# GpSimd takes every fifth group of nodes in the gating block of a graph network kernel

## The chip, the cores and the metric

The kernel runs on one core of one Trainium2 chip. A core has five engines that work side by side: TensorE (PE in the rows, with its weight loads as PEld), VectorE (DVE), ScalarE (ACT), GpSimd (POOL) and SyncE (SP), which here only issues transfers. The metric is the device time of one execution in microseconds, and the median over several runs is what counts. The profile is of one execution.

## What is computed

The reference is one layer of a graph network over 6250 nodes with 256 features each: a layer norm, a graph convolution over 100000 edges plus a linear attention, and then a second layer norm followed by a mixture of four experts whose scores come from an attention over 131072 edges. The part that matters here is the end of it:

```python
topk_s, topk_i = jax.lax.top_k(scores, TOP_K)
w = jax.nn.softmax(topk_s, axis=-1)
out = jnp.zeros_like(x)
for ei in range(NUM_EXPERTS):
    g = jnp.where(topk_i == ei, w, 0.0).sum(-1)
    hh = jax.nn.gelu(x @ W1[ei] + b1[ei], approximate=False)
    out = out + g[..., None] * (hh @ W2[ei] + b2[ei])
return out
```

and the caller adds this to x. Each node so gets x plus the sum over four experts of its gate times that expert's output row.

## The kernel before

The 6250 nodes lie as 128 partitions by 49 windows (`W`), 256 float32 features each, in the tile `X`. A "group of nodes" of the title is one such window, 128 nodes. The expert outputs are called y. For one window they are 4 x 256 numbers per partition, `Y` = 1024 numbers, 512 KB in all. They are worked out while the attention over the edges still gathers its rows, and stored to memory outside the core (`y_rest`, `y_last`), since they don't fit beside the rest.

The last block of the kernel turns the attention's state into gates and applies them. It starts when the attention ends. VectorE works out `gates` for all windows in some forty steps (lines 1847 to 1899) and signals `gates_ok`. Then the 49 windows are gated, and two parties share them by parity:

- VectorE takes the 25 even windows, two at a time (line 1906). For each expert it issues one operation per window, X = y times gate + X on 128 x 256, so a pair of windows costs eight operations. `link_on` puts a semaphore wait behind each couple of operations, because the next one reads what this one wrote.
- ScalarE and TensorE take the 24 odd windows. ScalarE multiplies each of the four y blocks by its gate (line 1820, tile `gy`), TensorE adds X and the four products in PSUM with an identity matrix (lines 1831 and 1834, tile `xp`), and ScalarE copies the sum back to X (line 1812, `take`). The copy of a window stands behind the four products of the next.

GpSimd has no work in this block. SyncE's queue feeds it and empties it, in the order of the windows. y lies in a ring of `RING_Y` = 27 places. 19 are loaded during the attention, two at the start of the last block, and six after `turned_back_ok`, when VectorE has left the room that they lie in. Then, window by window, SyncE waits until window w and all before it are done (`wait_done`), loads y for window w + 27 into the place that is free now, and after every seventh window stores those seven windows of X to the output. Loads beyond the ring are signalled in batches of five. The block ends with the last store.

Of the kernel before, what the change touches and what calls it, by code (L numbers as in the profile page):

```python
# [27 lines left out]
ALU = mybir.AluOpType  # L28
# [64 lines left out]
T_OF, T_NEXT, T_LAST, T_END = 0, SPREAD * P, SPREAD * P + P, SPREAD * P + 2 * P  # L93


def link_on(eng, sem):

    n = [0]

    def link(*steps):  # L100
        for s in steps:
            s.then_inc(sem, 1)
            n[0] += 1
        eng.wait_ge(sem, n[0])

    return link


def build(nc, x, src, dst, gat_edges, gnn_w, wq, wk_t, wv_t, wo_t, bo, lnkv, gat_w, att, gat_vec,
# [4 lines left out]
    def sb(name, shape, dt=F32):  # L114
        return stack[-1].enter_context(nc.sbuf_tensor(name, shape, dt))
# [7 lines left out]
    def sems(*names):  # L123
        return [sem(n) for n in names]
# [21 lines left out]


    tick = [lambda us: None]
    x_again = nc.dram_tensor("x_again", [NODES, D], F32).ap()
    y_last = nc.dram_tensor("y_last", [P, EXPERTS * D], F32).ap()  # L150
    y_rest = nc.dram_tensor("y_rest", [PAIRS, P, 2 * EXPERTS * D], F32).ap()
# [459 lines left out]
    with top:  # L611
# [97 lines left out]
        with nc.Block() as block:  # L709
            @block.vector  # L710
            def _(dve):
                link = link_on(dve, sort_s)
                dve.wait_ge(c_in, 16)

                def between():
                    dve.wait_ge(root_ok, 1)
                    link(dve.reciprocal(rinv[:, :], root[:, :]))
                    dve.sem_inc(rinv_ok, 1)
                sort_vector(dve, link, te, between)
# [93 lines left out]
        src_ps, spot_ps = (pb(n, [P, SPREAD + 1, P])[:, 0:SPREAD, :] for n in ("src_ps", "spot_ps"))  # L813
        next_ps, start_ps = win_ps[:, 0:W], win_ps[0:W, 64:65]
        tile_ps = win_ps[:, P:P + 2 * SPREAD].rearrange("p (k c) -> p k c", c=2)
        place_in, h_even, h_odd, h_out, step2 = sems("place_loaded", "h_even_scaled", "h_odd_scaled", "h_stored", "degree_step")

        with nc.Block() as block:
            @block.sync
# [21 lines left out]

            @block.vector
            def _(dve):
                link = link_on(dve, step2)
                keys = te["keys_sorted"].bitcast(I32)
                link(dve.tensor_scalar(sample_i[:, :], keys[:, ::256], ID_BITS, 0xFFFF, ALU.logical_shift_right,
                                       ALU.bitwise_and))
                link(dve.tensor_copy(sample_f[:, :], sample_i[:, :]))
                dve.wait_ge(filled, 3)
                samples_vector(dve, link, te)  # L850
                bounds_vector(dve, link, te)
                dve.sem_inc(te["first_known"], 1)
                dve.wait_ge(te["next_known"], 1)
                link(dve.tensor_copy(win_i[:, 0:1], start_ps), dve.tensor_tensor(deg[:, :], next_ps, first[:, 0:W], ALU.subtract))
                link(dve.tensor_scalar(win_i[:, 1:2], win_i[:, 0:1], 4, COPIES - 1, ALU.logical_shift_right, ALU.bitwise_and),
                     dve.tensor_scalar(win_i[:, 2:3], win_i[:, 0:1], 7, None, ALU.logical_shift_right),
                     dve.tensor_scalar(row_f[:, 0:W], deg[:, :], 1.0, None, ALU.max))
                dve.sem_inc(dis_in, 1)
                link(dve.tensor_copy(win_f[:, :], win_i[:, 1:3]))
                dve.sem_inc(te["win_known"], 1)  # L860
                dve.wait_ge(te["win_spread"], 1)
                link(dve.tensor_tensor(tile_at[:, :], tile_ps[:, :, 1], cst[:, C_JUMP:C_BASE], ALU.add),
                     dve.tensor_scalar(tile_copy[:, :], tile_ps[:, :, 0], float(COPY_ROWS), None, ALU.mult))
                lists_rows(dve, link, te)
                dis_vector(dve, link)
                for g in range(0, W // GROUP, 2):
                    gs = slice(g * GROUP, (g + 1) * GROUP)
                    dve.tensor_tensor(X[:, gs, :], X[:, gs, :], dis[:, gs].unsqueeze(2).to_broadcast([P, GROUP, D]),
                                      ALU.mult).then_inc(h_even, 1)
                link(dve.tensor_copy(over_i[:, 0, :], first[0:1, :]))  # L870
                link(dve.tensor_scalar(over_i[:, 1, :], over_i[:, 0, :], 4, None, ALU.logical_shift_right))
                link(dve.tensor_copy(over_f[:, 0, :], over_i[:, 1, 0:W]))
                link(dve.scalar_tensor_tensor(over_f[:, 0, :], over_f[:, 0, :], -16.0, first[0:1, 1:SLOTS], ALU.mult, ALU.add))
                link(dve.tensor_reduce(passes_f[:, 0:1], over_f[:, 0, :], AX.X, ALU.max))
                link(dve.tensor_scalar(passes_f[:, 0:1], passes_f[:, 0:1], 1.0 / (TPW * P), 0.5 - 0.5 / (TPW * P), ALU.mult, ALU.add))
                link(dve.tensor_scalar(passes_f[:, 0:1], passes_f[:, 0:1], MAGIC, None, ALU.add))
                link(dve.tensor_scalar(passes_f[:, 0:1], passes_f[:, 0:1], MAGIC, 1.0, ALU.subtract, ALU.max))
                link(dve.tensor_copy(passes_i[:, :], passes_f[:, 0:1]))
                lists_split(dve, link, te)
                lists_place(dve, link, te, idx_i[:, :], spot[:, :])  # L880
# [125 lines left out]
        def room(space):  # L1006
# [41 lines left out]
        mp = kvp[0][:, 0:D]  # L1048
        tp = [kvp[i][:, 0:D].rearrange("p (c q) -> p c q", c=2) for i in (1, 2)]
        landed = [sem(f"g_landed{c}") for c in range(ROWS // 2)]  # L1050
        (summed, squared, onehot, added, mix_s, w_in, centred, product, kv_sq, var_ok, root_ok, kv_ok, kv_used, bd_ok, bw_mm,
         bw_ok, m_mm, mx_ok, mid, room_free) = sems(
            "g_summed", "g_squared", "g_onehot", "g_added", "list2_step", "mix_loaded", "kv_centred", "kv_product",
            "kv_squared", "kv_var", "kv_root", "kv_ready", "kv_used", "bd_ready", "bw_product", "bw_ready", "m_product",
            "mx_ready", "mix_step", "room_free")
        (w2_in, xm, x_pre, var2_ok, root2_ok, rinv_ok, normed, turned, moved, h16, tab_ok, tab_out, own_in) = sems(
# [22 lines left out]
        with nc.Block() as block:  # L1079
            @block.vector  # L1080
            def _(dve):
                link = link_on(dve, mix_s)
                sums, now, limit = [0], [0.0], [0]

                def add_sum():
# [661 lines left out]
        gy = sb("gy", [P, 2, EXPERTS, D])  # L1747
        xp = [pb(f"xp{i}", [P, D]) for i in range(2)]

        def wait_done(eng, evens, odds):  # L1750

            for signal, count in ((even_done, evens), (odd_done, odds)):
                if count:
                    eng.wait_ge(signal, count)
        EARLY_Y = PREFETCH
        y_buf += [kept[:, 0:Y], tile_lists[:, 0:Y]]
        READY_Y = len(y_buf)
        y_buf += [gate_tmp[:, i * Y:(i + 1) * Y] for i in range(5)] + [flat(raw[:, :, :])[:, 0:Y]]
        RING_Y = len(y_buf)
# [15 lines left out]
        with nc.Block() as block:  # L1775
            @block.sync
            def _(sp):
                for w in range(EARLY_Y, READY_Y):
                    load_y(sp, w, RING_Y, y_soon)
                sp.wait_ge(turned_back_ok, 1)  # L1780
                for w in range(READY_Y, RING_Y):
                    load_y(sp, w, RING_Y, y_late)
                outs = 0
                for w in range(W):
                    wait_done(sp, w // 2 + 1, (w + 1) // 2)
                    if w + RING_Y < W:
                        load_y(sp, w + RING_Y, RING_Y, y_more[w // BATCH])
                    if w % GROUP == GROUP - 1:
                        g = w // GROUP
                        s, last = slice(g * GROUP, (g + 1) * GROUP), min(LAST, (g + 1) * GROUP)  # L1790
                        ov = out[0:FULL * W, :].rearrange("(p w) d -> p w d", w=W)
                        for p0, p1 in ((0, EVEN), (EVEN, FULL)):
                            sp.dma_start(ov[p0:p1, s, :], X[p0:p1, s, :]).then_inc(stored, 16)
                            outs += 1
                        if last > g * GROUP:
                            sp.dma_start(out[FULL * W + g * GROUP:FULL * W + last, :].unsqueeze(0),
                                         X[FULL:P, g * GROUP:last, :]).then_inc(stored, 16)
                            outs += 1
                sp.wait_ge(stored, 16 * outs)
# [3 lines left out]
            def _(act):  # L1803
# [5 lines left out]

                def take(k):  # L1810
                    act.wait_ge(added, k + 1)
                    act.activation(X[:, 2 * k + 1, :], xp[k % 2][:, :], ACT.Copy).then_inc(odd_done, 1)

                for k in range(W // 2):
                    w = 2 * k + 1
                    y_landed(act, w)
                    if k >= 2:
                        act.wait_ge(added, k - 1)
# [2 lines left out]
                                       scale=gates[:, w, e_:e_ + 1]).then_inc(scaled, 1)  # L1821
                    if k:
                        take(k - 1)
                take(W // 2 - 1)

            @block.tensor
            def _(pe):
                for k in range(W // 2):
                    if k >= 2:
                        pe.wait_ge(odd_done, k - 1)  # L1830
                    pe.matmul(xp[k % 2][:, :], ident, X[:, 2 * k + 1, :], start=True, stop=False)  # L1831
                    for e_ in range(EXPERTS):
                        pe.wait_ge(scaled, k * EXPERTS + e_ + 1)
                        mm = pe.matmul(xp[k % 2][:, :], ident, gy[:, k % 2, e_, :], start=False, stop=e_ == EXPERTS - 1)  # L1834
# [3 lines left out]
            def _(dve):  # L1838
# [59 lines left out]
                     dve.tensor_tensor(is_top[:, :, :], is_top[:, :, :], each(best[:, 1, :]), ALU.mult))  # L1898
                link(dve.tensor_tensor(gates[:, :, :], gates[:, :, :], is_top[:, :, :], ALU.add))
                dve.sem_inc(gates_ok, 1)  # L1900
                for w in range(0, W, 4):
                    pair = [v for v in (w, w + 2) if v < W]
                    for v in pair:
                        y_landed(dve, v)
                    for e_ in range(EXPERTS):
# [84 lines left out]
```

## Time and profile before

| | us |
|---|---|
| median of 3 runs | 2734.39 |
| lowest and highest | 2733.64, 2736.58 |
| the profiled execution, device time | 2741.97 |
| its span in the trace | 2740.2 |

The page of the profile gives busy time for each engine and a picture of the span in forty slices. The following digits are tenths of a slice, and a slice is 68.5 us, so the last block is the last digit and part of the one before.

```profile
## 1 busy us (share of the span) xinstructions
PE 1680.7 (61%) x6320; PEld 1268.4 (46%) x6320; DVE 1346.4 (49%) x3338; ACT 1010.0 (37%) x2407; POOL 1780.4 (65%) x1810
...
DVE  8998836665999597313210032333333333332347
...
POOL 1000647777777777777777777777777777777730
```

GpSimd is the busiest engine over the whole, with row gathers, and it is idle in the last slice. The shares over the whole say nothing of the last block, where other engines work. That block has to be read from its own stretch, from the end of the attention at 2645 us to the end at 2740 us.

### The profile page before, as it was taken

The numbers are of one execution on the slowest core, as the hardware profiler recorded it, in microseconds if no ns is written. First come the engines' busy times: TensorE is split into PE (matmuls) and PEld (weight loads), VectorE is DVE, ScalarE is ACT, GpSimd is POOL, SyncE is SP. The second block draws the span as 40 slices with busy tenths as digits, with TensorE's granted clock in tenths as the row PEclk, the third lists the DMA queues.
The fourth block names the chain that finished last, engine by engine and source line by source line (L and its number), as shares of the span: only waits on it lengthen the run. The fifth ranks groups of instructions, "written<-read, shape, count | busy, mean of one in ns | idle before, by whom it ended". The sixth has DMA issues, their size and how long they took to land. (4 is left out here: it accounts for less than half of the span.)

```text
span 2740.2 us, 25364 instructions
## 1 busy us (share of the span) xinstructions
PE 1680.7 (61%) x6320; PEld 1268.4 (46%) x6320; DVE 1346.4 (49%) x3338; ACT 1010.0 (37%) x2407; POOL 1780.4 (65%) x1810
## 2 busy tenths in 40 slices
PE   0520038787676650267767767888788877788007
PEld 0420025555443440145645456766667666677006
DVE  8998836665999597313210032333333333332347
ACT  6620025454333330134544322444434443444106
POOL 1000647777777777777777777777777777777730
PEclk9965559999556585589986679999999999999558
DMA  6001353343334585433333311111111111111408
GB/s 207 0 8 60 129 178 114 114 115 117 109 112 117 161 271 154 107 102 98 101 103 106 104 32 43 35 34 42 42 42 42 27 42 42 42 42 42 164 22 309
DMA packets 105325, 255.51 MB, mean 93 GB/s; under 512 B 34542, under 2 KB 53784, under 8 KB 102042
## 3 DMA queue, kind: packets, MB, share of 16 engines
q0 software_dynamic: 72464, 135.26, 19.5%
q1 hardware_dynamic: 30224, 111.35, 11.2%
q10 hardware_dynamic: 2554, 7.97, 1.0%
q8 instruction: 30, 0.49, 0.1%
q14 instruction: 53, 0.43, 0.1%
HBM read 189.52 MB, written 68.19 MB: 94 GB/s over the span
## 5 line engine op out<-in xcount | busy, mean ns | idle before, releaser
L1449 POOL DMA_INDIRECT a_rows<-tab_gat,a_stage x760 | 729.7, 960 | 237.8 <-issue 231.1
L1238 POOL DMA_INDIRECT row_buf<-tab_gnn,tile_lists x557 | 557.5, 1001 | 186.5 <-issue 167.0
L1421 PE MATMUL sum_ps<-row_buf,Dr 128*128 128x256 f32 x1114 | 420.2, 512 | 308.3 <-DMA row_buf<-tab_gnn,tile_lists 307.4
L1640 PE MATMUL yp<-room 128*128 128x256 f32 x1568 | 415.5, 428 | 178.5 <-ACT room L1663 178.5
L1421 PEld LDWEIGHTS sum_ps<-row_buf,Dr 128*128 128x128 f32 x1114 | 251.5, 249 | 447.8 <-DMA row_buf<-tab_gnn,tile_lists 275.5
L1640 PEld LDWEIGHTS yp<-room 128*128 128x128 f32 x1568 | 336.6, 218 | 252.3 <-ACT room L1663 185.5
L1269 ACT ACTIVATE Dr<-cst,tile_lists 128x128 f32<-128x128 f32 x833 | 254.4, 387 | 538.3 <-PE sum_ps L1421 519.2
L1630 PE MATMUL hid<-XT,room 128*128 (+2 forms) x1600 | 352.7, 376 | 11.5 <-PEq L1079 11.5
L1238 POOL DMA_INDIRECT room<-tab_gnn,tile_lists x276 | 277.9, 1007 | 87.3 <-issue 72.9
L1630 PEld LDWEIGHTS hid<-XT,room 128*128 128x128 f32 x1600 | 300.6, 191 | 51.9 <-issue 11.6
L1475 DVE TENSOR_TENSOR a_e<-a_rows,kept 128x20 f32<-128x20 f32 x152 | 29.6, 195 | 526.8 <-DMA a_rows<-tab_gat,a_stage 519.6
L1421 PE MATMUL sum_ps<-room,Dr 128*128 128x256 f32 x552 | 208.6, 513 | 99.3 <-DMA room<-tab_gnn,tile_lists 95.6
L557 ACT ACTIVATE a_stage<-idxa 128x5 int32 x156 | 32.2, 207 | 526.4 <-DMA a_rows<-tab_gat,a_stage 440.4
L230 DVE TENSOR_TENSOR room<-room 128x512 f32<-128x512 f32 x300 | 207.6, 692 | 10.1
L231 DVE TENSOR_TENSOR room<-room 128x512 f32<-128x512 f32 x300 | 205.4, 685 | 0.0
L1421 PEld LDWEIGHTS sum_ps<-room,Dr 128*128 128x128 f32 x552 | 126.4, 250 | 167.0 <-DMA room<-tab_gnn,tile_lists 97.5
L1663 ACT ACTIVATE room<-hid,b_sb 128x256 f32<-128x256 f32 (+1 forms) x400 | 156.2, 476 | 71.5 <-PE hid L1630 70.7
L334 POOL DMA_INDIRECT room<-dst_rowse,row_i x30 | 28.8, 961 | 187.0 <-DVEq L324 178.5
L1091 DVE SCALAR_TENSOR_TENSOR X<-sum_ps,dis,X 128x256 f32<-128x256 f32 x49 | 23.6, 482 | 253.0 <-PE sum_ps L1421 251.7
L1272 ACT ACTIVATE Dr<-Dr,ones 128x1024 f32<-128x1024 f32 (+1 forms) x105 | 119.8, 1141 | 3.4
L1342 PE MATMUL kvp<-room,XT 128*128 128x512 f32 x196 | 97.5, 622 | 0.0
L1698 DVE TENSOR_TENSOR y_sb<-yp,raw 128x512 f32<-128x512 f32 (+1 forms) x100 | 65.8, 678 | 61.7 <-PE yp L1640 51.3
(330 smaller groups left out, 2107.0 us busy)
## 6 DMA issues: line engine op xcount, KB each, us to landing
y_rest<-y_sb SPq DMA_DIRECT2D x24, 1024.0 KB, 3.9
src_rowsa<-room SPq DMA_DIRECT2D x32, 512.0 KB
XT<-y_rest SPq DMA_DIRECT2D x24, 512.0 KB, 10.1
a_rows<-tab_gat,a_stage POOLq DMA_INDIRECT x760, 2.4
room<-y_rest SPq DMA_DIRECT2D x19, 512.0 KB, 14.9
row_buf<-tab_gnn,tile_lists POOLq DMA_INDIRECT x557, 2.8
tab_gnn<-X SPq DMA_DIRECT2D x7, 896.0 KB, 7.3
x_again<-in_x SPq DMA_DIRECT2D x1, 6250.0 KB, 38.9
```

Of the source, the lines that this page charges most:

```text
L230: link(dve.tensor_tensor(vb[:, :, 0, :], lo, hi, ALU.min), dve.tensor_tensor(to, lo, hi, ALU.max))
L231: dve.tensor_tensor(to, lo, hi, ALU.max))
L1238: pool.indirect_dma_start(rows[t % ROWS], None, tab_gnn, row_index(idx_i, t)).then_inc(landed[t % ROWS // 2], 16)
L1269: act.activation(Dr[:, t % (2 * BATCH_D), :], iota, ACT.Square, bias=spot[:, t:t + 1]).then_inc(squared, 1)
L1272: act.activation(d, d, ACT.Relu, bias=ones[:, 0:1], scale=-4.0).then_inc(onehot, 1)
L1342: mm = pe.matmul(kvp[b][:, :], XT[:, c, w * P:(w + 1) * P], wkv[:, c, :], start=(c == 0), stop=(c == 1))
L1421: pe.matmul(ps[w % 3], Dr[:, t % (2 * BATCH_D), :], rows[t % ROWS], start=(j == 0), stop=(j == TPW - 1)).then_inc(summed, 1)
L1449: pool.indirect_dma_start(rows[:, q, r, :], None, tab_gat, row_index(stage[:, q, :], r)).then_inc(landed[q], 16)
L1630: mm = pe.matmul(hid[bank][:, f % 2, 0:cols], w1_sb[:, e_, c, f * P:(f + 1) * P], XT[:, c, ds(first_col, cols)], start=(c == 0), stop=(c = ...
L1640: mm = pe.matmul(yp[e_][:, v, :], hh[:, e_, k, v * P:(v + 1) * P], w2_sb[:, e_, k, :], start=(k == 0), stop=(k == FT - 1))
L1663: act.activation(hh[:, e_, f, 0:cols], hid[e_ % 2 * 2 + f // 2][:, f % 2, 0:cols], ACT.Gelu, bias=b1_sb[:, e_, f:f + 1]).then_inc(gelu_ok, 1)
L1698: dve.tensor_tensor(y_sb[:, 0:wins, e_, :], yp[e_][:, 0:wins, :], b2_sb[:, e_, :].unsqueeze(1).to_broadcast([P, wins, D]), ALU.add).then_i ...
```

## The change

In the last block the 49 windows are divided among three parties in place of two. GpSimd takes every window w with w mod 5 = 3, ten in all (3, 8, ... 48). The other 39 are dealt alternately: 20 to VectorE, 19 to ScalarE with TensorE. For one window GpSimd does four operations: the product of y (128 x 1024) with its gates, a sum of 512 numbers per partition that folds four blocks to two, and two sums of 256 into X. Each waits for the one before it. `wait_done` on SyncE now waits for three counts. One more place joins the ring of y, the tile `idxa` of the attention's plan, which is loaded at the start of the block. Two semaphores of GpSimd's are new. Three old ones (`degree_step`, `list2_step` and the sort's) are merged into one count that runs on, which moves no instruction.

```diff
@@ the last block @@
+        of_pool = [w for w in range(W) if w % 5 == 3]
+        others = [w for w in range(W) if w % 5 != 3]
+        of_vector, of_scalar = others[0::2], others[1::2]
+        pool_step, pool_done = sems("pool_gating_step", "pool_windows_done")
+        parts = sb("parts", [P, EXPERTS, D])
+
+        def wait_done(eng, w):
 
-            for signal, count in ((even_done, evens), (odd_done, odds)):
+            for signal, of in ((even_done, of_vector), (odd_done, of_scalar), (pool_done, of_pool)):
+                count = sum(v <= w for v in of)
                 if count:
                     eng.wait_ge(signal, count)
         EARLY_Y = PREFETCH
-        y_buf += [kept[:, 0:Y], tile_lists[:, 0:Y]]
+        y_buf += [kept[:, 0:Y], tile_lists[:, 0:Y], flat(ta["idx"][:, :, :])[:, 0:Y]]
         READY_Y = len(y_buf)
@@ scalar @@
-                for k in range(W // 2):
-                    w = 2 * k + 1
+                for k, w in enumerate(of_scalar):
                     y_landed(act, w)
@@ new @@
+            @block.gpsimd
+            def _(pool):
+                link = link_on(pool, pool_step)
+                pool.wait_ge(gates_ok, 1)
+                for w in of_pool:
+                    y_landed(pool, w)
+                    link(pool.tensor_tensor(parts[:, :, :], y_buf[w % RING_Y].rearrange("p (e d) -> p e d", e=EXPERTS),
+                                            gates[:, w, :].unsqueeze(2).to_broadcast([P, EXPERTS, D]), ALU.mult))
+                    link(pool.tensor_tensor(parts[:, 0:2, :], parts[:, 0:2, :], parts[:, 2:4, :], ALU.add))
+                    link(pool.tensor_tensor(X[:, w, :], X[:, w, :], parts[:, 0, :], ALU.add))
+                    link(pool.tensor_tensor(X[:, w, :], X[:, w, :], parts[:, 1, :], ALU.add))
+                    pool.sem_inc(pool_done, 1)
@@ vector @@
-                for w in range(0, W, 4):
-                    pair = [v for v in (w, w + 2) if v < W]
+                for k in range(0, len(of_vector), 2):
+                    pair = of_vector[k:k + 2]
```

GpSimd's queue at the end of the program. Before, it closes the attention's passes and has nothing in the last block:

```order
L1541 REGISTER_ALU
L1541 COMPARE_AND_BRANCH
L543 UNCONDITIONAL_BRANCH
L517 REGISTER_ALU [waits barrier_Pool_Activation_PE_DVE_SP_gather]
L517 COMPARE_AND_BRANCH
L1776 UNCONDITIONAL_BRANCH
```

Now, the same end and the first two of its ten windows (`parts` is the new tile for the products, `XT` and `room` hold places of the ring, `pool_gating_step` is the count on which each step waits for the one before):

```order
L1784 UNCONDITIONAL_BRANCH
L1833 UNCONDITIONAL_BRANCH
L1839 ISA
L1839 TENSOR_TENSOR parts<-XT,gates 128x1024 [waits y_loaded,gates_ready]
L1841 TENSOR_TENSOR parts<-parts 128x512 [waits pool_gating_step]
L1842 TENSOR_TENSOR X<-X,parts 128x256 [waits pool_gating_step]
L1843 TENSOR_TENSOR X<-X,parts 128x256 [waits pool_gating_step]
L1839 TENSOR_TENSOR parts<-XT,gates 128x1024 [waits pool_gating_step,y_loaded]
L1841 TENSOR_TENSOR parts<-parts 128x512 [waits pool_gating_step]
L1842 TENSOR_TENSOR X<-X,parts 128x256 [waits pool_gating_step]
L1843 TENSOR_TENSOR X<-X,parts 128x256 [waits pool_gating_step]
```

Forty operations stand there that were not there, and one ISA, a configuration of GpSimd, ahead of the wait for the gates.

SyncE's queue at the start of the last block, before:

```order
L1596 DMA kept<-y_rest 128x1024
L1596 DMA tile_lists<-y_rest 128x1024
L1596 DMA room<-y_rest 128x1024 [waits gates_turned_back]
L1596 DMA room<-y_rest 128x1024 x4
L1596 DMA raw<-y_rest 128x1024
L1596 DMA XT<-y_rest 128x1024 [waits even_windows_done]
L1596 DMA XT<-y_rest 128x1024 [waits odd_windows_done,even_windows_done] x6
```

and now:

```order
L1597 DMA kept<-y_rest 128x1024
L1597 DMA tile_lists<-y_rest 128x1024
L1597 DMA idxa<-y_rest 128x1024
L1597 DMA room<-y_rest 128x1024 [waits gates_turned_back]
L1597 DMA room<-y_rest 128x1024 x4
L1597 DMA raw<-y_rest 128x1024
L1597 DMA XT<-y_rest 128x1024 [waits even_windows_done]
L1597 DMA XT<-y_rest 128x1024 [waits odd_windows_done,even_windows_done] x2
L1597 DMA XT<-y_rest 128x1024 [waits pool_windows_done,odd_windows_done,even_windows_done] x4
```

One load has moved ahead of the wait for `gates_turned_back`, and from the fourth load behind the gating on, every load and store waits for GpSimd's windows as well.

## Rows read from the trace of the kernel before

**Rows 1.** Busy time by stretch: gates, gating, last store; columns in the second line.
```profile
core 0: us, PE busy (x) PEld busy (x) DVE busy (x) ACT busy (x) POOL busy (x), PEclk, DMA share, GB/s
2645.60:2680.90 35.30, 1.21 (x2) 0.49 (x2) 30.77 (x44) 3.06 (x4) 0.00 (x0) 0.50 0.16 51
2680.90:2735.00 54.10, 53.08 (x238) 46.19 (x238) 44.22 (x100) 47.48 (x120) 0.00 (x0) 0.97 0.92 361
2735.00:2740.20 5.20, 0.00 (x0) 0.00 (x0) 0.00 (x0) 0.00 (x0) 0.00 (x0) 0.89 0.53 175
```

**Rows 2.** Timeline of ScalarE: start, duration (us), operation; first windows and the last.
```profile
2680.91 3.30 ACT L1820 ACTIVATE gy<-XT,gates 128x256 f32<-128x256 f32 x8 [13.98 <-DVEq L1900]
2684.94 0.38 ACT L1812 ACTIVATE X<-xp 128x256 f32<-128x256 f32 x1 [0.73 <-PE xp L1834]
...
2687.10 0.38 ACT L1812 ACTIVATE X<-xp 128x256 f32<-128x256 f32 x1 [0.18 <-PE xp L1834]
...
2734.58 0.38 ACT L1812 ACTIVATE X<-xp 128x256 f32<-128x256 f32 x1 [1.77 <-PE xp L1834]
```

**Rows 3.** Timeline of VectorE, same columns: two linked steps, first pairs, the last.
```profile
2658.29 0.98 DVE L1861 TENSOR_TENSOR raw<-raw,vec 128x784 f32<-128x784 f32 x1
2659.30 0.98 DVE L1862 TENSOR_TENSOR raw<-raw,vec 128x784 f32<-128x784 f32 x1
...
2681.05 3.63 DVE L1906 SCALAR_TENSOR_TENSOR X<-XT,gates,X 128x256 f32<-128x256 f32 x8 [0.24 <-DVE gates L1899]
2684.91 3.63 DVE L1906 SCALAR_TENSOR_TENSOR X<-XT,gates,X 128x256 f32<-128x256 f32 x8 [0.22 <-DVE X L1906]
...
2727.54 2.05 DVE L1906 SCALAR_TENSOR_TENSOR X<-room,gates,X 128x256 f32<-128x256 f32 x4 [0.15 <-DVE X L1906]
```

**Rows 4.** Timeline of SyncE's queue: issues of the last block.
```profile
2677.55 2.31 SPq L1596 DMA_DIRECT2D room<-y_rest  x5
...
2684.77 5.75 SPq L1596 DMA_DIRECT2D XT<-y_rest  x7
...
2710.22 0.35 SPq L1596 DMA_DIRECT2D room<-y_last  x1
```

**Rows 5.** DMA view from 2676 us: bandwidth in forty slices, and SyncE's queue.
```profile
GB/s 0 129 313 229 371 358 345 378 416 424 421 416 424 431 408 406 406 401 426 425 403 399 416 418 421 421 434 398 424 422 393 185 89 304 195 0 62 300 199 0
...
q1 hardware_dynamic: 5146, 21.08, 84.4%
```

**Rows 6.** GpSimd's groups by shape: count, busy us, mean ns, idle before.
```profile
L736 POOL MEMSET X<- 32x12544 f32 x1 | 10.5, 10547 | 0.3 <-POOLq L1981 0.3
...
L744 POOL TENSOR_TENSOR shift<-ssum,rinv 128x49 f32<-128x49 f32 x1 | 0.3, 291 | 81.7 <-DVEq L718 81.7
...
L1981 POOL MEMSET const-bfloat16-1.0<- 128x1 bf16 x1 | 0.1, 102 | 0.0
```

**Rows 7.** Timeline from 0 us: VectorE's first operations beside GpSimd's memsets.
```profile
0.73 10.55 POOL L736 MEMSET X<- 32x12544 f32 x1 [0.29 <-POOLq L1981]
...
10.78 1.05 DVE L563 CAST room<-room 128x1024 f32<-128x1024 int32 x1 [5.00 <-DMA room<-in_dst]
```

**Rows 8.** Timeline from 90 us: GpSimd's one two-operand operation beside VectorE.
```profile
94.59 0.47 DVE L717 RECIPROCAL rinv<-root 128x49 f32<-128x49 f32 x1
95.20 0.29 POOL L744 TENSOR_TENSOR shift<-ssum,rinv 128x49 f32<-128x49 f32 x1 [81.70 <-DVEq L718]
95.20 0.83 DVE L245 TENSOR_SCALAR room<-room,cst 128x1024 f32<-128x1024 f32 x1
```

**Rows 9.** VectorE's groups by shape, same columns as Rows 6.
```profile
L275 DVE CAST room<-room 128x1024 f32<-128x1024 int32 x2 | 1.3, 696 | 0.0
...
L255 DVE TENSOR_SCALAR room<-room,cst 128x1024 f32<-128x1024 f32 x6 | 4.5, 753 | 0.2
...
L230 DVE TENSOR_TENSOR room<-room 128x512 f32<-128x512 f32 x300 | 207.6, 692 | 10.1
...
L1190 DVE TENSOR_TENSOR X<-X,kvp 128x256 f32<-128x256 f32 x49 | 20.6, 421 | 130.7 <-PE kvp L1372 129.9 <-DVE room L1181 0.7 <-DVE room L1204 0.2
```

**Rows 10.** Timeline of GpSimd behind its one change of configuration.
```profile
1117.68 0.52 POOL L488 PARTITION_ALL_REDUCE most<-lefta  x1 [5.79 <-issue]
```

## What was predicted

> **What bounds the kernel now.** I read the stretches of the last block first, then the timelines of its parties, then the transfers. The block falls in three [rows 1]. From 2645.6 to 2680.9 us VectorE alone works out the gates. From 2680.9 to 2735.0 us the windows are gated, and the reader is to see that GpSimd does nothing there while PE is busy for 53.08 us, ScalarE for 47.48 and VectorE for 44.22 of the 54.10. From 2735.0 to 2740.2 us only the last store runs, 5.2 us.
>
> Of the two parties the one of ScalarE and PE ends last. Its copies of X are 2687.10 - 2684.94 = 2.16 us apart and the 24th ends at 2734.58 + 0.38 = 2734.96 us [rows 2]. VectorE needs 2684.91 - 2681.05 = 3.86 us for a pair of windows, 1.93 for one, and is through at 2727.54 + 2.05 = 2729.6 us [rows 3]. The transfers are the third limit. From about 2690 to 2727 us they run at 400 to 430 GB/s almost without a gap, and SyncE's queue moves 21.08 MB in all behind 2676 us [rows 5]. The last y is issued at 2710.22 us [rows 4]. So three things lie within some ten microseconds of each other, and a party with free hands can take work off the first two only.
>
> **The change part by part.** The sums are made against the profiled execution, whose span is 2740.2 us. The median of the runs is 2734.39, so I add each difference to that.
>
> *ScalarE and PE* keep 19 of 24 windows: 5 x 2.16 = 10.8 us less, last copy at 2724.2 us. *VectorE* keeps 20 of 25, ten pairs: 10 x 3.86 = 38.6 us, through at 2719.7 us if nobody is in its way. Both would so give about 10 us, if the third party is ready in time.
>
> *GpSimd's window.* The trace has one operation of this kind on GpSimd, the product of 128 x 49 in 0.291 us, and a memset of 12544 numbers per partition in 10.547 us, which is 0.84 ns each. The shortest memsets take 0.10 us [rows 6]. A window has 1024 + 512 + 256 + 256 = 2048 results in four operations. The low end takes the memset's pace: 2048 x 0.84 ns + 4 x 0.10 = 2.1 us. The high end charges all of the product of 49 above 0.10 us to its numbers: 0.19 us / 49 = 3.9 ns, 8.0 + 0.4 = 8.4 us. In between, a result needs two reads and a write where the memset has one write. If the three follow each other an element costs 3 x 0.84 = 2.5 ns, if the write hides behind the reads 1.7. I take the middle, 2.1 ns, which leaves 0.291 - 49 x 2.1 ns = 0.19 us for the start of an operation. I take it because it is nearest to the only row of this kind. A window is then 2048 x 2.1 ns + 4 x 0.19 = 5.06 us, and with four waits on its own count of 0.03 us, as between two linked steps of VectorE (2659.30 - 2658.29 - 0.98) [rows 3], 5.2 us. Ten windows are 52 us. By 1.7 and 2.5 ns they would be 44 and 60 us.
>
> The Trainium skill (GPSIMD Engine Reference, section Elementwise — side-by-side cycle accounting) gives 4497 ns for a sum of 2048 numbers per partition; with three more starts the window would be about 5.1 us and the sum below a microsecond shorter, an estimate.
>
> *So GpSimd becomes the last.* Alone it would end at 2680.9 + 52 = 2732.9 us, two microseconds ahead of what ScalarE did before, not ten. ScalarE's gain and VectorE's stay covered behind it, since window 48, the last, is GpSimd's own, and the last store waits for it.
>
> *GpSimd and VectorE at once.* This is the term that decides. In the block before GpSimd is idle, so no row shows the two together there. Two places elsewhere do. A cast of 128 x 1024 on VectorE takes 1.05 us while GpSimd's memset has 0.50 us still to run [rows 7], and 0.696 us alone: 0.36 us lost of 0.50 [rows 9]. And a scalar operation of 128 x 1024 that starts with GpSimd's product at 95.20 us takes 0.83 us where its like takes 0.753 [rows 8, 9]. So the two do keep each other from something. VectorE's gating operation has another form, with y and X both read from SBUF. The low bound for it is no effect, 0 us. The high bound is that while one works the other stands: 38.6 us of VectorE on top of 52 of GpSimd. I take a value between: an operation of VectorE stands in the way only while its 256 numbers stream. 512 numbers take 692 ns and 256 take 421 [rows 9], so that is 0.27 us, and 8 x 10 operations are 21.7 us. This part and GpSimd's 52 us go one after the other: 73.7 us. The gating ends at 2754.6 us in place of 2735.0, for VectorE and GpSimd about together if a couple of VectorE's operations comes between two of GpSimd's (40 couples, 40 operations).
>
> *What hangs on it.* SyncE's queue waits for the windows in order, so from window 3 on a late window of GpSimd or VectorE holds back the loads for ScalarE as well. At 7.4 us for each five windows window 20 is done near 2718 us, and the last load is issued there in place of 2710.22 us [rows 4]. ScalarE will wait for y now and then, but it has 30 us to spare by the sum, so that costs nothing. The added place in the ring takes one load of 0.52 MB out of the 21.08 [rows 5], 1.3 us of transfer at 415 GB/s. It is hidden before and after: nothing but gathers run when it is issued. If GpSimd were fast this cover would go and the transfers bound: 20.6 MB at 415 GB/s are 49.6 us from 2679 us, to 2728.6 us at the earliest. The configuration of GpSimd ahead of its first product costs 5.79 us where it stood in the way [rows 10]; here it has the 35.3 us of the gates to hide in [rows 1], as ahead of the product at 95.20 us, which starts 0.14 us behind its input [rows 8]. The merged counts move nothing.
>
> The last store stays 5.2 us [rows 1]. Sum: 73.7 us of gating in place of 54.1 is +19.6 us, and 2734.4 + 19.6 = **2754.0 us**.
>
> **The rivals.**
>
> *Strict turns.* Each operation of GpSimd shuts out VectorE whole and lets one operation through, not a couple. GpSimd's 40 then run with 40 of VectorE's: 52 + 40 x 0.27 = 62.8 us, and the other 40 of VectorE's 80 follow at 0.48 us (3.86 / 8 [rows 3]): 19.3 us. Together 82.1 us, +28.0, 2762.4 us. With VectorE's operations at 0.48 us each throughout it is 90.6 us, +36.5, 2770.9 us. For it: the two places where VectorE lost time. Against it: it lost 0.36 of 0.50 us, not all.
>
> The Trainium skill (SBUF — State Buffer, section Who interferes with whom) says that a VectorE instruction with two SBUF inputs contends with a GpSimd instruction that reads SBUF, and that the first to start holds the shared pair of ports for its whole instruction. By that rule it is this rival; the cast in the trace agrees in kind, with 0.36 us lost.
>
> *No effect on each other.* GpSimd's 52 us stand alone: gating ends at 2732.9 us, -2.1 us, 2732.3 us. For it: the rows with a loss are of other forms than the gating operation.
>
> *GpSimd is also faster than I take it.* This is the case that ends on the other side, faster by over 0.2%, which is 5.5 us. About this much a measurement of this kernel can tell from no change. Without any mutual loss, a window on GpSimd has to cost under (54.1 - 5.5) / 10 = 4.86 us. At 1.7 ns a number it is 4.4 us and ten end at 2725 us, level with ScalarE's 2724.2 and just before the transfers: with those -6 to -10 us, say 2725.5 us. For it: 4.86 us lies well inside 2.1 to 8.4. Against it: it needs both unknowns at their good ends.
>
> *No mutual loss, GpSimd slower.* At 2.5 ns a number ten windows are 60 us, +6, 2740.3 us.
>
> **How the numbers follow.** Mutual loss near the sum (2744 to 2760 us) 0.40, strict turns 0.16, GpSimd slower without a loss, or a loss of a few microseconds, 0.12, no effect 0.17, GpSimd fast without a loss 0.15. The forecast is 2754.0. The range leaves out half of the fast case and the far part of the strict one: 2726 to 2768. Faster by over 0.2% is the fast case with a bit of the next, 0.17. Within 0.2% is most of the no-effect case and half of the slower GpSimd, 0.20. Slower is the rest, 0.63.
>
> **What would show it.** GpSimd's product, sums and start-to-start time of a window: 5.2 us alone, some 7.4 beside VectorE. VectorE's gating operations: 482 ns as before if there is no effect, longer or further apart if there is; a pair at 3.86 us says no effect, 7.4 the forecast, over 8 the strict turns. Before the store the last operation should be GpSimd's on X. ScalarE's copies should be more than 2.16 us apart where y is late. The forecast is wrong if the pair stays near 3.86 us, or if GpSimd's first product starts over a microsecond after the gates.

## The result, and the profile after

The changed kernel takes 2752.06 us (median of 4 runs, 2749.89 to 2755.03) against 2734.59 us before. The ratio is 1.0064, with a 95% interval of 1.0046 to 1.0081: 17.5 us slower. The forecast was 2754.0 us and slower. How much of its mechanism held is another question.

The stretches of the last block, cut at the same events as in [rows 1]:

```profile
core 0: us, PE busy (x) PEld busy (x) DVE busy (x) ACT busy (x) POOL busy (x), PEclk, DMA share, GB/s
2639.40:2674.71 35.31, 1.18 (x2) 0.46 (x2) 30.76 (x44) 3.06 (x4) 0.00 (x0) 0.50 0.21 62
2674.71:2746.02 71.31, 46.36 (x188) 39.01 (x188) 68.05 (x80) 37.39 (x95) 48.55 (x40) 0.84 0.74 267
2746.02:2751.60 5.58, 0.00 (x0) 0.00 (x0) 0.00 (x0) 0.00 (x0) 0.00 (x0) 0.50 0.53 172
```

The gates take 35.3 us as before and the last store 5.6 in place of 5.2. The gating takes 71.3 us in place of 54.1. That is +17.2 and +0.4 us, 17.6 us together, where the medians differ by 17.5. The block starts 6.2 us earlier than in the profiled execution before, which was itself 7.4 us over its median, so the spans (2751.6 and 2740.2 us) understate the change. Look at VectorE: 80 operations take 68.05 us, where 100 took 44.22. PE and ScalarE have less to do and do it. GpSimd is busy for 48.55 us.

GpSimd's timeline, the first window, the fifth, the eighth and the end of the tenth:

```profile
2674.77 1.89 POOL L1839 TENSOR_TENSOR parts<-XT,gates 128x1024 f32<-128x1024 f32 x1 [42.36 <-DVEq L1920]
2676.74 1.33 POOL L1841 TENSOR_TENSOR parts<-parts 128x512 f32<-128x512 f32 x1
2678.14 0.79 POOL L1842 TENSOR_TENSOR X<-X,parts 128x256 f32<-128x256 f32 x1
2679.01 0.79 POOL L1843 TENSOR_TENSOR X<-X,parts 128x256 f32<-128x256 f32 x1
2679.98 1.90 POOL L1839 TENSOR_TENSOR parts<-XT,gates 128x1024 f32<-128x1024 f32 x1 [0.18 <-POOL X L1843]
...
2695.65 1.89 POOL L1839 TENSOR_TENSOR parts<-room,gates 128x1024 f32<-128x1024 f32 x1 [0.18 <-POOL X L1843]
2697.62 1.33 POOL L1841 TENSOR_TENSOR parts<-parts 128x512 f32<-128x512 f32 x1
2699.03 0.79 POOL L1842 TENSOR_TENSOR X<-X,parts 128x256 f32<-128x256 f32 x1
2699.90 0.80 POOL L1843 TENSOR_TENSOR X<-X,parts 128x256 f32<-128x256 f32 x1
...
2720.50 2.17 POOL L1839 TENSOR_TENSOR parts<-XT,gates 128x1024 f32<-128x1024 f32 x1 [5.95 <-DMA room<-y_rest]
...
2736.32 0.79 POOL L1843 TENSOR_TENSOR X<-X,parts 128x256 f32<-128x256 f32 x1
```

A window costs 2679.98 - 2674.77 = 5.21 us. Nothing waits in it but the steps for each other. The last product shown starts after a wait for y, while VectorE is at work, and takes 2.17 us in place of 1.89; the two others that had waited for y take 2.06 and 1.98 us. VectorE in the fifth window of GpSimd, the two tiles apart so that each operation has its own row:

```profile
2695.98 1.84 DVE L1926 SCALAR_TENSOR_TENSOR X<-XT,gates,X 128x256 f32<-128x256 f32 x1 [0.23 <-DVE X L1926]
2697.74 1.49 DVE L1926 SCALAR_TENSOR_TENSOR X<-room,gates,X 128x256 f32<-128x256 f32 x1
2699.27 0.83 DVE L1926 SCALAR_TENSOR_TENSOR X<-XT,gates,X 128x256 f32<-128x256 f32 x1
2700.03 0.95 DVE L1926 SCALAR_TENSOR_TENSOR X<-room,gates,X 128x256 f32<-128x256 f32 x1
...
2715.27 0.48 DVE L1926 SCALAR_TENSOR_TENSOR X<-tile_lists,gates,X 128x256 f32<-128x256 f32 x1
...
2745.54 0.48 DVE L1926 SCALAR_TENSOR_TENSOR X<-kept,gates,X 128x256 f32<-128x256 f32 x1
```

Set the two side by side. GpSimd's product ends at 2697.54, VectorE's first operation at 2697.82. GpSimd's fold ends at 2698.95, the second at 2699.23. GpSimd's sums end at 2699.82 and 2700.70, the third and fourth at 2700.10 and 2700.98. So each operation of VectorE ends 0.28 us behind one of GpSimd's, whatever its own length. It is one for one. The product counts too, though it reads y and the gates and does not touch X, so it is not X as a shared tile that the two collide on. Where GpSimd waits for y (2715.27 us) or is through (2745.54 us) the same operation takes 0.48 us as in [rows 3]. GpSimd's last operation ends at 2737.11 us, ScalarE's last at 2732.06, and VectorE alone works on to 2746.02.

Who waited for whom in the block (for whom, total us, times, longest):

```profile
ACT gy L1827 <- DMA room<-y_rest: 7.3, 1, 7.3
...
POOL parts L1839 <- DMA room<-y_rest: 5.9, 1, 5.9
ACT gy L1827 <- DMA XT<-y_rest: 5.0, 1, 5.0
...
POOL parts L1839 <- DMA XT<-y_rest: 3.4, 1, 3.4
```

And SyncE's own waits behind 2683 us:

```profile
SPq L1597 <- DVEq L1928: 25.9, 5, 11.0
SPq L1762 <- DVEq L1928: 22.3, 5, 7.8
```

The late windows of VectorE hold back SyncE, and so the loads for the others. GpSimd stands for 10.3 us in all because of that (5.9 + 3.4 + 1.0), ScalarE for 13.8 (7.3 + 5.0 + 1.5). In that time VectorE runs free.

### The profile page after: what moved, and what is told of

It is laid out like the page before. It is cut to its first block and busy times, and to the rows that moved or that the text cites. A ratio compares the mean times of both kernels' runs of the same rounds, so it can differ in the third digit from the quotient of the medians.

```text
span 2751.6 us, 25274 instructions
## 1 busy us (share of the span) xinstructions
PE 1671.0 (61%) x6270; PEld 1257.2 (46%) x6270; DVE 1369.3 (50%) x3318; ACT 999.9 (36%) x2382; POOL 1823.0 (66%) x1850
## 5 line engine op out<-in xcount | busy, mean ns | idle before, releaser
L1641 PE MATMUL yp<-room 128*128 128x256 f32 x1568 | 409.4, 423 | 179.7 <-ACT room L1664 179.7
```

The source lines that it names most:

```text
L1641: mm = pe.matmul(yp[e_][:, v, :], hh[:, e_, k, v * P:(v + 1) * P], w2_sb[:, e_, k, :], start=(k == 0), stop=(k == FT - 1))
```

## The experiments

The theory after this reading: an operation of VectorE with two inputs in SBUF and an operation of GpSimd that reads SBUF exclude each other, GpSimd hardly waits for its turn, and VectorE gets one operation for each of GpSimd's. The rivals: any work of GpSimd slows VectorE; both lose to each other, by the time that each needs the port, as the prediction had it; or the delay comes from y that SyncE brings late.

**GpSimd busy, but only writing.** The gating of its ten windows is left out.

```diff
-                    link(pool.tensor_tensor(parts[:, :, :], y_buf[w % RING_Y]..., gates[:, w, :]..., ALU.mult))
-                    link(pool.tensor_tensor(parts[:, 0:2, :], parts[:, 0:2, :], parts[:, 2:4, :], ALU.add))
-                    link(pool.tensor_tensor(X[:, w, :], X[:, w, :], parts[:, 0, :], ALU.add))
-                    link(pool.tensor_tensor(X[:, w, :], X[:, w, :], parts[:, 1, :], ALU.add))
+                    link(pool.memset(parts[:, :, :], 0.0))
...
```

> GpSimd's four operations of a window are replaced by four memsets of the tile of products (128 x 1024 each), linked as before, so GpSimd is busy and writes SBUF but reads nothing. The gating of its ten windows is left out. If it is GpSimd's reading that stops VectorE: VectorE's gating operations take 0.48 us each as in the kernel before, a couple of windows 3.86 us, the gating ends about 50 us after the gates, some 20 us sooner than with the change (71 us). If any activity of GpSimd on SBUF stops VectorE (or its writes): operations of 1 to 2 us again and about 70 us.

One execution: 2726.62 us. The groups by shape of this run:

```profile
L1840 POOL MEMSET parts<- 128x1024 f32 x10 | 9.5, 952 | 0.6
...
L1925 DVE SCALAR_TENSOR_TENSOR X<-XT,gates,X 128x256 f32<-128x256 f32 x36 | 16.0, 482 | 1.7 <-DVE X L1925 0.9 <-DVE gates L1918 0.2
L1925 DVE SCALAR_TENSOR_TENSOR X<-room,gates,X 128x256 f32<-128x256 f32 x32 | 14.8, 482 | 4.9 <-DMA kept<-y_rest 2.6 <-DMA room<-y_rest 1.4 <-DVE X L1925 0.5
```

Forty memsets of 0.95 us stand beside VectorE, and its operations take 482 ns. In the kernel before they took the same:

```profile
L1906 DVE SCALAR_TENSOR_TENSOR X<-XT,gates,X 128x256 f32<-128x256 f32 x48 | 21.1, 482 | 2.0 <-DVE X L1906 1.1 <-DVE gates L1899 0.2
```

A GpSimd that only writes does not stop these operations of VectorE. That is shown for this form alone: the cast of [rows 7], another form with one input, did lose time beside a memset. The gating takes 46.5 us from the gates to GpSimd's last memset (2671.95 to 2718.43), less than the 50 expected, and in it VectorE waits 4.0 us for transfers of y (2.6 + 1.4) and GpSimd 5.6. At 2726.6 us the run is 8.6 us under its kernel before (2735.25), but that is a lower end for the change without the loss, since GpSimd has 4.0 us of work a window here in place of 5.

**GpSimd without VectorE.** The gating of VectorE's twenty windows is left out.

```diff
-                    for e_ in range(EXPERTS):
-                        link(*[dve.scalar_tensor_tensor(X[:, v, :], y_buf[v % RING_Y]..., gates[:, v, e_:e_ + 1], X[:, v, :],
-                                                        ALU.mult, ALU.add) for v in pair])
                     dve.sem_inc(even_done, len(pair))
```

> VectorE's gating operations are left out (its twenty windows stay ungated), GpSimd and ScalarE work as in the change. If GpSimd is the one that always gets its turn: its window takes 5.2 us as beside VectorE, the product 1.89 us, the sums 1.33, 0.79 and 0.79. If both lose to each other, as the prediction took it: its window alone is shorter, by up to 4 x 0.27 = 1.1 us, so 4.1 to 5.0 us.

One execution: 2731.22 us. GpSimd's timeline:

```profile
2674.22 1.89 POOL L1839 TENSOR_TENSOR parts<-XT,gates 128x1024 f32<-128x1024 f32 x1 [42.26 <-DVEq L1920]
2676.19 1.26 POOL L1841 TENSOR_TENSOR parts<-parts 128x512 f32<-128x512 f32 x1
2677.53 0.73 POOL L1842 TENSOR_TENSOR X<-X,parts 128x256 f32<-128x256 f32 x1
2678.34 0.72 POOL L1843 TENSOR_TENSOR X<-X,parts 128x256 f32<-128x256 f32 x1
2679.25 1.89 POOL L1839 TENSOR_TENSOR parts<-XT,gates 128x1024 f32<-128x1024 f32 x1 [0.18 <-POOL X L1843]
```

A window is 5.03 us alone and 5.21 beside VectorE. GpSimd so loses 0.06 or 0.07 us on each of three operations and nothing on the product. Both expectations miss a bit: it is not quite undisturbed, but its loss is 0.18 us a window, not the 1.1 us taken for the test, and far from the 2.2 us between the 5.2 and 7.4 us of the prediction. The time of this run, 4.0 us under its kernel before, is the better guide to what the change could have gained without the loss: ten windows of 5.03 us are 50.3 us of gating.

**GpSimd's work in smaller pieces.** The product in four operations and the fold in two, eight for a window. The two sums into X stay.

```diff
-                    link(pool.tensor_tensor(parts[:, :, :], y_buf[w % RING_Y]..., gates[:, w, :]..., ALU.mult))
-                    link(pool.tensor_tensor(parts[:, 0:2, :], parts[:, 0:2, :], parts[:, 2:4, :], ALU.add))
+                    for e_ in range(EXPERTS):
+                        link(pool.tensor_tensor(parts[:, e_, :], y_buf[w % RING_Y][:, e_ * D:(e_ + 1) * D],
+                                                gates[:, w, e_:e_ + 1].to_broadcast([P, D]), ALU.mult))
+                    for e_ in range(2):
+                        link(pool.tensor_tensor(parts[:, e_, :], parts[:, e_, :], parts[:, e_ + 2, :], ALU.add))
```

> GpSimd's product in four operations of 256 numbers and the fold in two, so eight operations of about 0.8 us for a window in place of four of 0.79 to 1.89. If VectorE gets one operation for each operation of GpSimd: 80 turns for its 80 operations, no rest behind GpSimd. Each turn is one operation of GpSimd with its wait, 0.87 us, so a window of GpSimd is 7.0 us and ten end at 70 us, level with VectorE: gating 66 to 72 us, +12 to +18 us against the kernel before, and VectorE's operations never wait longer than about 0.9 us. If the two share the port by time: GpSimd's 70 us and 22 us of VectorE follow each other, 92 us, +38 us.

Measured: 2746.27 us, ratio 1.0042 (1.0025 to 1.0059), 11.0 us over the kernel before and 6 us better than the change, although GpSimd has more operations to start. First VectorE's row of the change, then GpSimd's and VectorE's of this run:

```profile
L1926 DVE SCALAR_TENSOR_TENSOR X<-XT,gates,X 128x256 f32<-128x256 f32 x36 | 42.7, 1221 | 1.7 <-DVE X L1926 0.9 <-DVE gates L1919 0.2
```

```profile
L1843 POOL TENSOR_TENSOR parts<-parts 128x256 f32<-128x256 f32 x20 | 15.8, 789 | 1.6
L1840 POOL TENSOR_TENSOR parts<-XT,gates 128x256 f32<-128x256 f32 x20 | 13.2, 658 | 44.3 <-DVEq L1922 42.4 <-POOL X L1845 0.7
...
L1928 DVE SCALAR_TENSOR_TENSOR X<-XT,gates,X 128x256 f32<-128x256 f32 x36 | 27.9, 810 | 1.7 <-DVE X L1928 0.9 <-DVE gates L1921 0.2
```

VectorE's mean falls from 1221 ns for this group to 810 ns. Gating takes 65.2 us, from 2673.39 to 2738.58, and GpSimd's last operation ends 0.28 us before VectorE's: 80 turns for 80 operations and no rest. It is a microsecond under the range expected, since a piece of the product takes 0.66 us and not 0.8. Sharing by time, each engine standing for the other's work, gave 92 us. That theory is out.

**VectorE's running sum in PSUM.** Only the first of four operations on a window reads two inputs from SBUF.

```diff
+        vp = [pb(f"vp{i}", [P, D]) for i in range(2)]
...
-                        link(*[dve.scalar_tensor_tensor(X[:, v, :], y_buf[v % RING_Y]..., gates[:, v, e_:e_ + 1], X[:, v, :],
-                                                        ALU.mult, ALU.add) for v in pair])
+                        last = e_ == EXPERTS - 1
+                        link(*[dve.scalar_tensor_tensor(X[:, v, :] if last else vp[i][:, :], y_buf[v % RING_Y]...,
+                                                        gates[:, v, e_:e_ + 1], vp[i][:, :] if e_ else X[:, v, :],
+                                                        ALU.mult, ALU.add) for i, v in enumerate(pair)])
```

> The change, with VectorE's running sum in PSUM: of four operations on a window only the first reads y and X from SBUF, the other three read y from SBUF and the sum from PSUM. If two SBUF inputs are what makes VectorE wait: only 20 of 80 operations wait, for a part of one operation of GpSimd each, about 0.7 us, 14 us in all. 38.6 + 14 = 53 us of gating, as GpSimd's own 52 us: 2732 to 2738 us, 14 to 20 us faster than the change and level with the kernel before. If the wait has another cause (y late, SBUF writes, any two inputs): no gain on the change, 2750 us or more.

Measured: 2734.97 us, ratio 0.9999 (0.9990 to 1.0009), 17 us better than the change. VectorE's line by tiles (duration in ns, least, median, most):

```profile
L1928 DVE SCALAR_TENSOR_TENSOR vp<-XT,gates,vp x18: 483/489/490, 2676.6 to 2714.0; 128x256 f32<-128x256 f32 x18
...
L1928 DVE SCALAR_TENSOR_TENSOR vp<-XT,gates,X x9: 770/1497/2090, 2673.0 to 2711.2; 128x256 f32<-128x256 f32 x9
L1928 DVE SCALAR_TENSOR_TENSOR X<-XT,gates,vp x9: 475/481/481, 2678.4 to 2714.9; 128x256 f32<-128x256 f32 x9
```

Same kernel, same engine, same size, GpSimd at work beside all three: with y and X both from SBUF an operation takes 0.77 to 2.09 us, with the sum from PSUM 0.48, and never more than 0.49. The last row writes X to SBUF and is not slowed either. So it is the two inputs that count, not where the output goes. GpSimd shows the same from its side. Its last sum of a window stands beside operations with the sum in PSUM alone, and takes 727 ns as it does without VectorE, where the sum before it takes 790:

```profile
L1843 POOL TENSOR_TENSOR X<-X,parts 128x256 f32<-128x256 f32 x10 | 7.9, 790 | 0.8
...
L1844 POOL TENSOR_TENSOR X<-X,parts 128x256 f32<-128x256 f32 x10 | 7.3, 727 | 0.8
```

Gating takes 52.8 us, with 53 expected.

**Five windows for GpSimd in place of ten.**

```diff
-        of_pool = [w for w in range(W) if w % 5 == 3]
+        of_pool = [w for w in range(W) if w % 10 == 3]
```

> GpSimd takes five windows (w mod 10 = 3), the other 44 are dealt alternately, 22 and 22. By turns, one operation of VectorE for each of GpSimd's and GpSimd undisturbed: 20 operations of GpSimd let 20 of VectorE's 88 through in 5 x 5.22 = 26.1 us, the other 68 take 0.48 us each, 32.6 us; gating 58.8 us against 54.1, so +4.7 us, 2739 to 2741 us. If what costs is a late start or y held back by SyncE rather than the turns, it would be the same whatever the count, +15 us or more. If five windows are little enough to fit: VectorE 22 windows in 42.5 us, ScalarE 22 in 49.7 us, -4 us.

Measured: 2740.16 us, ratio 1.0015 (1.0005 to 1.0024), 4.3 us over the kernel before (2735.86) and inside the range expected. Gating 59.0 us, from 2673.99 to 2732.96, where one for one gave 58.8. GpSimd waits 25.3 us for y in it and ends 8.0 us before VectorE. So the price grows with the count of GpSimd's operations, and a smaller share only loses less.

**The added place alone**, in the kernel before.

```diff
-        y_buf += [kept[:, 0:Y], tile_lists[:, 0:Y]]
+        y_buf += [kept[:, 0:Y], tile_lists[:, 0:Y], flat(ta["idx"][:, :, :])[:, 0:Y]]
```

> The kernel before with the added place in the ring of y alone. It takes one load of 0.52 MB out of the busy stretch, but ScalarE and PE set the end there and wait for no transfer: -0.5 to +0.5 us. If transfers had a share in the end of the kernel before: up to 1.3 us faster.

Measured: 2735.56 us, ratio 0.9998 (0.9989 to 1.0008). Nothing, as costed.

**Two versions that might beat the kernel before.** The first keeps the sum in PSUM and deals the windows by cost. The second gives GpSimd nothing and deals them between the other two.

```diff
-        of_pool = [w for w in range(W) if w % 5 == 3]
-        others = [w for w in range(W) if w % 5 != 3]
-        of_vector, of_scalar = others[0::2], others[1::2]
+        cost, free = (2.5, 2.17, 5.3), [0.0, 0.0, 0.0]
+        taken = ([], [], [])
+        for w in range(W):
+            i = min(range(3), key=lambda j: free[j] + cost[j])
+            free[i] += cost[i]
+            taken[i].append(w)
+        of_vector, of_scalar, of_pool = taken
```

> VectorE's running sum in PSUM as in the run before, and the windows dealt by cost: 19 to VectorE, 21 to ScalarE, 9 to GpSimd. GpSimd 9 x 5.15 = 46.4 us, ScalarE 21 x 2.16 + 2.2 = 47.6 us, VectorE 36.7 us of work and some 0.7 us of waiting for each of 19 first operations, 50 us. Gating ends 48 to 50 us after the gates, 4 to 6 us sooner than in the kernel before: 2729 to 2731 us. If the transfers bound it, no sooner than with GpSimd writing only: 47.5 us, 2727 us.

Measured: 2730.87 us, ratio 0.9983 (0.9974 to 0.9992), 5.0 us under its kernel before (2735.86). Gating 50.1 us, from 2675.70 to 2725.77. VectorE is the last, ScalarE ends 1.1 us and GpSimd 2.2 us before it. It is the only complete version here that is faster than the kernel before beyond its interval, though by less than 0.2%. Against the version with PSUM and even dealing (2734.97) it is 4.1 us.

> No windows for GpSimd, VectorE takes 26 and ScalarE 23, with the added place. VectorE 26 x 1.93 = 50.2 us, ScalarE 23 x 2.16 + 2.2 = 51.9 us: gating 52 us against 54.1, so 2 us faster, 2732.5 us. If the transfers already limited the kernel before, nothing.

No window is GpSimd's here. The costs were 1.93 and 2.17, which gives 26 windows to VectorE and 23 to ScalarE. Measured: 2733.55 us, ratio 0.9993 (0.9984 to 1.0002). Gating takes 53.1 us in place of the 52 expected. TensorE's clock can account for the difference. PE does next to nothing during the gates and is at 0.50 there [rows 1]. Here are two stretches of 4 us from the first window, of the kernel before and of this one:

```profile
2680.90:2684.90 4.00, 3.43 (x9) 0.56 0.98 322
2684.90:2688.90 4.00, 4.00 (x21) 1.00 1.00 351
```

```profile
2673.17:2677.17 4.00, 3.45 (x8) 0.50 1.02 382
2677.17:2681.17 4.00, 4.00 (x14) 0.71 0.99 375
```

The third number is PE's busy time, in brackets its matmuls, then the granted clock (0.50 is 1.2 GHz of 2.4). In the second stretch 21 matmuls run at 1.00 in the kernel before, and 14 run here, where the clock rises later (0.71 over the stretch). The kernel before with the added place, dealt as before, had 15 at 0.77 there, and its gating took 55.2 us (2676.92 to 2732.13) in place of 54.1. So ends set by PE scatter by about a microsecond. The gain of this version, if there is one, is below what these runs can tell.

## Why the prediction came out as it did

The number is right, the sign is right, and the term that made both was put together wrongly.

*What bounds.* Right: ScalarE with PE at 2.16 us a window, VectorE at 1.93, and the transfers near behind. The run in which GpSimd only writes shows how near the transfers are: once VectorE is not stopped, all three parties wait for y (4.0, 5.6 and 1.2 us) within 46.5 us of gating.

*GpSimd's window.* 5.2 us was taken and 5.21 measured, in part by luck, since errors made up for each other. For the sums the guess was right: alone they take 0.73 us for 256 numbers and 1.26 for 512, which is 2.1 ns a number and 0.19 us for the start. But the product takes 1.89 us where the formula gives 2.34. The waits between steps are 0.08 us and once 0.18, not 0.03, and VectorE adds 0.18.

*That the two would lose to each other.* Right as to VectorE, wrong as to how. The step that failed is "this part and GpSimd's 52 us go one after the other: 73.7 us". It charged 0.27 us for each of 80 operations to both engines. In fact GpSimd loses 0.18 us a window. VectorE does need about that much, as its operation ends 0.28 us behind GpSimd's, but most of it is not GpSimd's time: GpSimd's gap between two steps (0.08 us) and its start (0.19 us) make 0.27 us. If it does not read in them, VectorE's turn fits in nearly free. Ahead of the product the gap is 0.18 us, and there it loses nothing. This account is an estimate that fits the numbers; no run separates it.

VectorE loses not its streaming time but everything up to the end of GpSimd's operation, and is let through once for each. What holds is: GpSimd's 40 operations with 40 of VectorE's in 10 x 5.21 = 52.1 us, and the other 40 at 0.48 us, 19.3 us, in the time when GpSimd stands. Together 71.4 us, and 71.3 measured. The rival of strict turns had the right mechanism at the wrong price, since it made GpSimd wait 10.8 us for VectorE (82.1 us). That the forecast of 73.7 us came so near is luck: it added 21.7 us to GpSimd's 52 for VectorE's streaming, and what stands there is 19.3 us of operations that GpSimd's count left over. The rule of the Trainium skill on which that rival leaned (SBUF — State Buffer, section Who interferes with whom: two SBUF inputs against a GpSimd instruction that reads) is borne out by the runs, also in that a write-only instruction does no harm (482 ns). The cast that the prediction set beside that rule was no instance of it: it has one input, and the memset beside it reads nothing [rows 7].

*Who is last.* Wrong. The prediction wanted VectorE and GpSimd to end about together, with GpSimd's operation on X in front of the store. GpSimd ended 8.9 us before VectorE. A pair of VectorE's windows took 10.45 us beside GpSimd and 3.86 without, not an even 7.4. By the prediction's own sign, over 8 us, that is the strict turns.

*What hangs on it.* Right in kind. The last load went out 42.4 us behind the gates (2717.15 - 2674.71) where some 37 were reckoned, ScalarE waited 13.8 us for y and it cost nothing. What the prediction missed is that GpSimd would wait too, 10.3 us, and that this is where VectorE catches up.

*What was costed at nothing.* Right: the added place (0.9998), and GpSimd's configuration, which lies ahead of the wait for the gates: the first product starts at 2674.77 us, with ScalarE's first at 2674.71.

## What to carry to other kernels

Before work goes to an idle GpSimd, look at what VectorE does in that stretch. If VectorE's operations read two tensors from SBUF and GpSimd's read SBUF, as here, each of GpSimd's stops VectorE until it ends and lets one operation through, so each instruction of GpSimd costs VectorE its own length less one operation. Put one of VectorE's inputs in PSUM and the loss goes for that operation (0.48 us again). Then deal the work by each party's measured cost: that was worth another 4.1 us here, and only the version with both beat the kernel before beyond its interval.

## What the runs showed that was not expected

- The turns are counted in instructions, not in time. The same work of GpSimd in twice as many, smaller instructions made the kernel 6 us faster.
- GpSimd hardly pays: 0.06 to 0.07 us an operation, and nothing on the product of 1024 numbers, except when it comes back from a wait for y into VectorE's work (0.09 to 0.28 us).
- GpSimd's product with a gate repeated 256 times is cheaper than its sums: 1.89 us for 1024 numbers, where the slope of the sums gives 2.34. Whether that is the repeated operand or the multiplication, no run tells.
- An operation of VectorE that takes y from SBUF and the sum from PSUM is as fast as one with both from SBUF and nobody beside it: 481 to 489 ns against 482.
